# Attention on one core: output projection from high and low halves in three f16 products, the clip moved to GpSimd, and a new order and bank cycle for all engines

### What does this kernel compute?

```python
q = (queries @ Wq.T + bq).reshape(b, nq, H, D_K)...          # 16 batches, 128 tokens, 16 heads of 64
k, v = ...                                                    # the same from ctx
g = relu(einsum('bnmd,hd->bhnm', emb, Wg) + bg)               # emb: sin/cos of 100*log(clip(|d|, 1e-3)) of the boxes
a = einsum('bhqd,bhkd->bhqk', q, k) / sqrt(D_K)
mn = softmax(log(clip(g, 1e-06)) + a, axis=-1)
out = einsum('bhqk,bhkd->bqhd', mn, v).reshape(b, nq, H * D_V)
x = x + out @ Wo.T + bo                                       # 1024 -> 128
```

### Which lines change?

1. The weights of the output projection are kept as f16 high and low halves (times 64). The preparation still makes the f32 weights for the bias row, so it evacuates those two groups twice on ACT and makes two low halves on DVE.
2. In each slot the turned attention is copied to f16 by ACT (before: f32), DVE makes its low half from PSUM (two new operations in a slot), and the output projection is 24 f16 products in place of eight f32 ones. It waits for the low half. The residual scales by 1/4096.
3. The clip of the geometry arguments is done by POOL in place of DVE (one for each batch).
4. The order of work in a slot changes on PE, ACT, DVE and POOL, and so does the cycle of the PSUM banks: k and q of the next batch are projected first in the slot, ahead of the scores.

```diff
--- before.py
+++ after.py
@@ -193,7 +193,7 @@
     buf = dict(
         xT2=sb("xT2", [P, 2, B, P], F16, scope),
         wT2=sb("wT2", [P, 3, 2, CH, P], F16, scope),
-        woT=sb("woT", [P, CH, P], F32, scope),
+        woT2=sb("woT2", [P, 2, CH, P], F16, scope),
         kron2=sb("kron2", [P, 2, H0, GN], F16, scope),
         spin=sb("spin", [P, B, P], F16, scope),
         spun=sb("spun", [P, QUARTERS, H0, P // SIDES], F16, scope),
...
@@ -227,6 +227,7 @@
         return steps["spent"][-1]
 
     raw = sb("raw", [P, 4, CH, P], F32, scope)
+    woT = sb("woT", [P, CH, P], F32, scope)
     xn = sb("xn", [P, B, P], F32, scope)
     box = sb("box", [P, B, 4], F32, scope)
     place = sb("place", [P, B, 4], F32, scope)
@@ -303,6 +304,8 @@
 
         if n < 4:
             return ctxT2[:, 0, 4 * n:4 * n + 4], ctxT2[:, 1, 4 * n:4 * n + 4], 1.0
+        if n >= 14:
+            return woT2[:, 0, 4 * n - 56:4 * n - 52], woT2[:, 1, 4 * n - 56:4 * n - 52], W_UP
         if 8 <= n < 12:
             return xT2[:, 0, 4 * n - 32:4 * n - 28], xT2[:, 1, 4 * n - 32:4 * n - 28], 1.0
         k, half = divmod(n - 4, 2) if n < 8 else (2, n - 12)
@@ -413,8 +416,9 @@
             nc.scalar.copy(emb2[:, 0, 0], wave[:, 0]).then_inc(emb_hi, 1)
             for n in range(6, 14):
                 evacuate(n)
-            evacuate_wo(14)
-            evacuate_wo(15)
+            for n in (14, 15):
+                evacuate_wo(n)
+                evacuate(n)
             for c in range(CH):
                 spun_high(c)
 
@@ -622,7 +626,7 @@
                                    op0=ALU.mult, op1=ALU.add).then_inc(spin2_ready, 1)
             dve.wait_ge(bias_psum, 1)
             v.tensor_scalar(biasT[:], psA[:, 3, 0:3 * CH], W_UP, None, ALU.mult).then_inc(biasT_ready, 1)
-            for n in range(6, 14):
+            for n in range(6, 16):
                 low_half(n)
             for c in range(CH):
                 if c == 4:
...
@@ -755,7 +759,7 @@
     att = sb("att", [P, 2, H0, DK], F32, scope)
     spin_now = sb("spin_now", [P, 2, P], F16, scope)
     place_now = sb("place_now", [P, P + 2 * NG], F32, scope)
-    attT = sb("attT", [P, CH, P], F32, scope)
+    attT2 = sb("attT2", [P, 2, CH, P], F16, scope)
 
     def bank(name):
         return scope.enter_context(nc.psum_tensor(name, [P, HG, P], F32))
@@ -764,9 +768,10 @@
     psG = [scope.enter_context(nc.psum_tensor(f"psG{z}", [P, PAIR, P // SIDES], F32)) for z in range(SIDES)]
     psS = [bank("psS0"), bank("psS1")]
     aux = [bank("aux0"), bank("aux1"), bank("aux2")]
-    psM = [[aux[0], aux[1]], [aux[2], aux[1]]]
+    psM = [[aux[0], aux[2]], [aux[1], aux[2]]]
+    psP = [aux[1], aux[2]]
+    psO = aux[1][:, 0]
     first_q1, first_k1 = (psG[z][:].rearrange("p a m -> p (a m)").rearrange("p (j m) -> p j m", m=P) for z in range(SIDES))
-    psO = aux[0][:, 0]
 
     pool_gate = sem("pool_gate")
     qp_psum, q_ready, kp_psum, k_ready, vp_psum, vhi_ready, v_ready = (
@@ -774,8 +779,8 @@
     max_psum, negmax_ready, score_psum, prob_ready, geo_psum, gprob_ready, gphi_ready, gplo_ready = (
         sem(n) for n in ("max_psum", "negmax_ready", "score_psum", "prob_ready", "geo_psum", "gprob_ready",
                          "gphi_ready", "gplo_ready"))
-    pv_psum, rsum_ready, att_ready, attT_psum, attT_ready, op_psum, x1_ready, stat_ready = (
-        sem(n) for n in ("pv_psum", "rsum_ready", "att_ready", "attT_psum", "attT_ready", "op_psum",
+    pv_psum, rsum_ready, att_ready, attT_psum, attT_hi, attT_lo, op_psum, x1_ready, stat_ready = (
+        sem(n) for n in ("pv_psum", "rsum_ready", "att_ready", "attT_psum", "attT_hi", "attT_lo", "op_psum",
                          "x1_ready", "stat_ready"))
     dist_ready, square_ready, clip_ready, log_ready, turns_ready, whole_ready, frac_ready = (
         sem(n) for n in ("geo_dist_ready", "geo_square_ready", "geo_clip_ready", "geo_log_ready", "geo_turns_ready", "geo_whole_ready",
@@ -875,6 +880,12 @@
                 gated()
                 nc.gpsimd.tensor_tensor(arg[:, par], arg[:, par], arg[:, par], ALU.mult).then_inc(square_ready, 1)
 
+            def clip(g, par):
+                pool.wait_ge(square_ready, g - 1)
+                gated()
+                nc.gpsimd.tensor_scalar(flat(arg[:, par]), flat(arg[:, par]), least2[:, 0:1], 0.0, ALU.max,
+                                        ALU.add).then_inc(clip_ready, 1)
+
             def log_cycles(g, par):
                 pool.wait_ge(log_ready, g - 1)
                 after(pool, frac_ready, g - 3)
@@ -890,29 +901,34 @@
             spin_of(0, 0)
 
             def slots(b, par, quarter):
-                if par == 0 and made(b + 2):
+                even, odd = par == 0 and made(b + 2), par == 1 and made(b + 1)
+                if even:
                     if known(b, 0):
                         distance(b + 2, 0)
+                    square(b + 2, 0)
                     distance(b + 3, 1)
-                    square(b + 2, 0)
-                elif par == 1 and made(b + 1):
+                if odd:
                     log_cycles(b + 1, 0)
-                    if made(b + 3):
-                        distance(b + 3, 0)
-                if par == 0 and made(b + 2):
+                if even:
                     square(b + 3, 1)
+                if odd and made(b + 3):
+                    distance(b + 3, 0)
                 low_gprob(b, 0)
                 low_gprob(b, 1)
                 if not known(b, B - 1):
                     spin_of(b + 1, 1 - par)
+                if even:
+                    clip(b + 2, 0)
+                if odd:
+                    log_cycles(b + 2, 1)
+                if even:
+                    clip(b + 3, 1)
+                if odd:
+                    low_emb(b + 1, 0)
                 if par == 0:
                     low_emb(b + 1, 1)
-                elif made(b + 1):
-                    log_cycles(b + 2, 1)
                 low_gprob(b, 2)
                 low_gprob(b, 3)
-                if par == 1 and made(b + 1):
-                    low_emb(b + 1, 0)
                 if known(b, 0):
                     for t in range(4):
                         add_bias(t)
@@ -1015,7 +1031,9 @@
 
             def out_part(into, chunks):
                 for c in chunks:
-                    mm = mm_(into, attT[:, c], woT[:, c], start=(c == 0), stop=(c == CH - 1))
+                    for a_part, w_part in ((0, 0), (0, 1), (1, 0)):
+                        mm = mm_(into, attT2[:, a_part, c], woT2[:, w_part, c], start=(c == 0 and a_part + w_part == 0),
+                                 stop=(c == CH - 1 and a_part == 1))
                 return mm
 
             def out_proj():
@@ -1039,85 +1057,88 @@
                 first, last = known(b, 0), known(b, B - 1)
                 nxt = 1 - par
 
+                if not last:
+                    if first:
+                        pe.wait_ge(negmax_ready, 2)
+                    after(pe, v_ready, 2 * b)
+                    k_proj(b + 1, 0, aux[2])
+                    pe.wait_ge(q_ready, 2 * b + 2)
+                    q_proj(b + 1, 0, aux[0])
                 after(pe, prob_ready, UN * b)
                 scores(par, 0)
                 pe.wait_ge(q_ready, 2 * b + 2)
                 pe.wait_ge(k_ready, 2 * b + 2)
-                if first:
-                    pe.wait_ge(negmax_ready, 2)
+                if not last:
+                    pe.wait_ge(k_ready, 2 * (b + 1) + 1)
+                else:
+                    pe.wait_ge(v_ready, 2 * b)
+                after(pe, x1_ready, b - 1)
                 maxima(par, 1)
-                less_maxima(b, 0)
-                if not last:
-                    after(pe, x1_ready, b - 1)
-                    k_proj(b + 1, 0, aux[0])
-                if not first:
-                    wait_pv(b - 1, 2)
-                    pv(nxt, 2)
-                if not last:
-                    pe.wait_ge(negmax_ready, UN * b + 3)
-                    q_proj(b + 1, 0, aux[2])
                 after(pe, emb_lo_odd if par else emb_lo_even, b + 1 if par else b)
                 after(pe, gprob_ready, UN * b)
                 pe.wait_ge(spin_ready, b + 1)
                 geometry(b, par, quarter, 0)
+                less_maxima(b, 0)
+                if not first:
+                    wait_pv(b - 1, 2)
+                    pv(nxt, 2)
+                pe.wait_ge(negmax_ready, UN * b + 3)
+                v_proj(b, 0, psP[0])
+                if not last:
+                    pe.wait_ge(q_ready, 2 * (b + 1) + 1)
+                    pe.wait_ge(negmax_ready, UN * b + 4)
+                    maxima(nxt, 0)
                 pe.wait_ge(prob_ready, UN * b + 2)
                 scores(par, 1)
-                if not last:
-                    pe.wait_ge(k_ready, 2 * (b + 1) + 1)
-                else:
-                    pe.wait_ge(x1_ready, b - 1)
-                v_proj(b, 0, aux[0])
                 if not first:
                     wait_pv(b - 1, 3)
```

(154 more changed lines are left out.)

### What does the profiler show before the change?

The page is one execution under the profiler, slowest core; times in us unless marked ns, Lnnn a source line. Parts: engine busy times, 40 slices in busy tenths (PEclk is TensorE's granted clock), DMA queues, the critical chain, the costliest instruction groups (busy, mean ns, idle before and its releaser), DMA issues. The chain is left out here.

```text
span 515.0 us, 14922 instructions
## 1 busy us (share of the span) xinstructions
PE 415.2 (81%) x5703; PEld 316.8 (62%) x5715; DVE 395.2 (77%) x942; ACT 360.1 (70%) x676; POOL 285.5 (55%) x327
## 2 busy tenths in 40 slices
PE   6337887999999999999998574462999318999996
PEld 5226777888888888888886421250555214566664
DVE  7986586898888888898988598863677787666665
ACT  4586595989899898989884477743888435655553
POOL 3542686757677767767452145035898430667562
PEclk9767998999999999999999955755555557999999
DMA  8400700000000000000000061014000000000000
GB/s 201 134 1 1 181 2 3 1 3 3 3 0 0 2 3 1 0 0 3 4 3 1 3 99 26 0 30 110 3 3 2 2 0 1 0 3 22 22 17 26
DMA packets 19251, 11.83 MB, mean 23 GB/s; under 512 B 10064, under 2 KB 17128, under 8 KB 19192
## 3 DMA queue, kind: packets, MB, share of 16 engines
q1 hardware_dynamic: 18220, 10.07, 8.6%
q0 software_dynamic: 384, 0.60, 0.6%
q10 hardware_dynamic: 588, 0.36, 0.3%
HBM read 6.64 MB, written 1.05 MB: 15 GB/s over the span
## 5 line engine op out<-in xcount | busy, mean ns | idle before, releaser
L852 POOL TENSOR_TENSOR gprob<-gprob 128x512 f16<-128x512 f32 x64 | 76.4, 1210 | 56.2 <-ACT gprob L1148 56.1
L2194 POOL TENSOR_TENSOR inter<-inter 128x512 f16<-128x512 f32 x30 | 34.7, 1157 | 23.7 <-ACT inter L2246 23.7
L1148 ACT CAST gprob<-gprob 128x512 f16<-128x512 f32 x64 | 38.0, 617 | 14.0 <-DVE gprob L1235 14.0
L1235 DVE SCALAR_TENSOR_TENSOR gprob<-psG,prob 128x512 f32<-128x512 f32 x64 | 41.1, 683 | 6.2 <-issue 3.8
L1227 DVE TENSOR_REDUCE negmax<-aux 128x4 bf16<-128x512 f32 x64 | 41.6, 683 | 2.3 <-PE aux L960 1.7
L1932 POOL TENSOR_TENSOR cmat<-cmat 128x512 f16<-128x512 f32 x32 | 39.7, 1265 | 4.8 <-ACT cmat L2006 4.8
L2239 ACT ACTIVATE act_g<-psEG 128x512 f32<-128x512 f32 x32 | 19.1, 597 | 30.7 <-PE psEU L2361 30.2
L2324 DVE TENSOR_TENSOR prod<-act_g,psEU 128x512 f32<-128x512 f32 x32 | 22.0, 687 | 23.1 <-ACT act_g L2239 22.9
L1129 ACT ACTIVATE qT<-aux,biasT 128x128 f32<-128x128 f32 x124 | 35.4, 373 | 4.9 <-PE aux L937 4.9
L1172 ACT ACTIVATE prob<-psS 128x512 f32<-128x512 f32 x64 | 34.9, 602 | 4.6 <-PE psS L978 4.5
L1005 PE MATMUL psV<-vx,gprob 128*128 128x65 f16 x768 | 34.3, 195 | 4.5 <-issue 2.0
(11 more groups left out here) (367 smaller groups left out, 1186.6 us busy)
## 6 DMA issues: line engine op xcount, KB each, us to landing
kS<-ctxT SPq DMA_DIRECT2D x24, 64.0 KB, 2.3
out_dram<-x_sb SPq DMA_DIRECT2D x4, 256.0 KB, 2.4
qS<-qT SPq DMA_DIRECT2D x12, 64.0 KB, 2.9
raw<-in_L_xattn_Wq_dram SPq DMA_DIRECT2D x1, 512.0 KB, 10.2
raw<-in_L_xattn_Wk_dram SPq DMA_DIRECT2D x1, 512.0 KB, 6.9
raw<-in_L_xattn_Wv_dram SPq DMA_DIRECT2D x1, 512.0 KB, 6.9
raw<-in_L_xattn_Wo_dram SPq DMA_DIRECT2D x1, 512.0 KB, 6.5
w<-in_L_ffn_w_dram SPq DMA_DIRECT2D x2, 256.0 KB, 3.0
```

The source lines that it names most:

```text
L852: nc.gpsimd.tensor_tensor(side(gprob2[:, pair, 1], z), side(gprob[:, pair], z), side(gprob2[:, pair, 0], z), ALU.subtract).then_inc(gplo_r ...
L1148: nc.scalar.copy(side(gprob2[:, pair, 0], z), side(gprob[:, pair], z)).then_inc(gphi_ready, 1)
L1235: v.scalar_tensor_tensor(out=side(gprob[:, pair], z), in0=psG[z][:], scalar=1e-6 * G_UP, in1=side(prob[:, pair], z), op0=ALU.max, op1=ALU. ...
L2194: nc.gpsimd.tensor_tensor(inter2[:, ring, 1], inter[:, ring], inter2[:, ring, 0], ALU.subtract).then_inc(lo_ready, 1)
```

### How long did it take before?

| | |
|---|---|
| time, median of 3 | 517.16 us (517.08 to 519.4) |
| the profiled execution: time, span | 516.8 us, 515.0 us |
| busy in the span: PE, DVE, ACT, POOL | 81%, 77%, 70%, 55% |
| attention loop in the trace | about 50 to 293 us |
| PE busy, 134 to 242 us | 106.5 of 108 us |
| DVE busy, ACT busy, 134 to 242 us | 94.2 us, 96.3 us |

### Faster or slower?

New time over old: 1.0257, so slower.

The changed kernel takes 531.32 us against 518.26 us: the ratio is 1.0257, with a 95% interval of 1.0221 to 1.0294. It is slower by 13.1 us.

What follows compares the result with a forecast made beforehand. The prediction took PE to bound the attention loop, with DVE or ACT next. Its terms, -6.8 us in the loop, +1.3 preparation and +0.5 tail, summed to -5.0 us: 512.2 us, range 507.0 to 519.0.

Steps and rivals of the forecast that it cites:

- PE bounds the loop, and 24 f16 products save it 0.65 us in a slot: Attention loop: PE is busy for 13.03 and 13.90 us in two slots; the output projection falls from 1.99 to 1.34 us.
- Two middle slots of 13.4 and 13.9 us, from which the period falls to 13.2 us: Attention loop: slot lengths read from two profile windows; a period near 13.2 us saves 6.8 us over 15 slots.
- POOL has room for the clip: Attention loop: POOL, busy for at most 11.0 us in a slot, can take the clip that held DVE for 0.70 us.
- DVE gains only 0.68 us a slot and comes to 12.6 of 13.2 us: DVE in each slot: two low halves of 0.69 us come, one 0.70 us clip goes, giving about 12.6 us.
- The new order realises 0.45 of the 0.65 us: Work order in each slot: with PE and DVE both near full, 0.45 of PE's 0.65 us saving shortens the period.
- Preparation 1.3 us, tail 0.5 us: Costs outside the loop: extra ACT evacuations and DVE low halves add 1.3 us before; the last batch's low half adds 0.5 us.
- The strongest way to the other side: DVE evacuates banks late, PE waits 0.6 us more per slot, time 520 us; slower by over 0.5% had chance 0.19.

### Why was the prediction wrong?

The prediction said 512.2 us, faster by 1%; the kernel took 531.32 us against 518.26 us and so became slower by 2.57% (ratio 1.0221 to 1.0294).

**The main cause** is the clip on POOL. It takes 2.00 us there, nearly three times what it took on DVE (0.70 us), and two of them in one slot make POOL late with the turns of the next batch (a geometry argument in cycles, which DVE needs). DVE, in its new order, has the fraction that reads them ahead of its second maxima, and PE's next group waits for those maxima. With the clip put back on DVE and all else as changed, the kernel took 520.8 us in place of 531.3 us: 10.5 us of the loss of 13.1 us. In the trace of the changed kernel DVE stands for about 1.2 us before that fraction in each odd slot, and PE for up to 0.9 us behind it; a pair of slots takes 29.56 us against 28.25 us before. With a multiply and add on POOL in the clip's place, which leaves the maximum out and takes 0.62 us, it took 521.5 us: the length of the instruction is what counts. With the fraction moved behind DVE's second weighing of the scores and the clip left at 2 us, it took 524.2 us: more than half of the way from POOL to PE runs through this one place.

Point by point:

- *PE bounds the loop, and 24 f16 products save it 0.65 us in a slot.* The size was right. In the timeline the group holds PE for 1.32 us against 1.99 us before. That it becomes time was wrong: with the clip back on DVE, a pair of slots takes 28.27 us, against 28.25 us before, and with the multiply and add 28.12 us. Hardly anything of 1.3 us in a pair came through.
- *Two middle slots of 13.4 and 13.9 us, from which the period falls to 13.2 us.* This was a misreading of the kernel before. The window of 13.4 us leaves out the first 0.95 us of its slot. From residual to residual an odd slot takes 14.36 us and an even one 13.91 us, so the period before was 14.13 us, and DVE was busy for 12.93 us in the odd slot and not for 12.2.
- *POOL has room for the clip.* This is the step that failed most. It took the room from two windows (7.6 and 11.0 us busy in 13.4 and 13.9 us) and gave the clip no price on POOL. Two clips of 2.00 us, both in the even slot, are 4.0 us on top of 11.0 us in a slot of 13.9 us. POOL's work moved into other places, and even so it was busy for 13.40 of 13.80 us, and what stood in its order behind the clips came late. The rows of before have no maximum on POOL, but two nearby prices:

```profile
...
L869 POOL TENSOR_SCALAR arg<-place_now 128x128 f32<-128x128 f32 x44 | 19.1, 448 | 2.3 <-POOL place_now L865 2.3
...
L882 POOL TENSOR_SCALAR turns<-arg 128x512 f32<-128x512 f32 x11 | 6.8, 618 | 1.0
```
  Four of the first, which add and multiply by two columns, take 1.73 us in the timeline for the 512 columns of a clip, and the turns, a multiply and add with two numbers, take 0.62 us. Either could have been a price, 0.6 or 1.7 us, and even the upper one turned out low.
- *DVE gains only 0.68 us a slot and comes to 12.6 of 13.2 us.* This averages over two slots that differ. Both clips stood in the even slot, so the odd slot gives up nothing and gets two low halves of 0.68 us: 12.93 + 1.36 = 14.3 us by the rows, in a slot that took 14.36 us before. With the clip back on DVE it is busy for 13.51 of 13.97 us in an odd slot and its instructions stand end to end. The kernel with the clip on DVE took 520.8 us, and 515.8 us with the two low halves taken away besides; a pair of slots fell by 0.53 us, from 28.27 to 27.74 us. That is a part of where PE's saving went, and whether the work of the low halves counts or the wait for them isn't shown. The other part is not settled: PE's weight loads still wait for DVE's low half of v and for maxima, 3.8 us from 134 to 242 us.
- *The new order realises 0.45 of the 0.65 us.* This was a guess without a row. With only the projection changed, and the low halves placed in the old order, PE waited for them in every slot and the kernel took 535.9 us; with the new order as well (and the clip on DVE) it took 520.8 us. So the new order makes the faster product bearable. What it is worth with the f32 product isn't shown, as no run had that.
- *Preparation 1.3 us, tail 0.5 us.* The first projection of the loop starts at 50.95 us against 50.41 us, so 0.5 us. From the fifteenth residual to the last takes 7.15 us against 7.53 us before. Both terms were too large, and neither matters beside the second slot, which the prediction left out: four bias additions on POOL, 4.94 us, stand ahead of the turns, and DVE now asks for those early. PE stood for 5.9 us there, and 4.9 us of it are left with the clip on DVE, where the first residual comes 4.0 us later than before and the last one 4.8 us. That the bias additions cause it is read from the trace; no run moved them.
- *The strongest way to the other side.* The prediction saw PE waiting for DVE's evacuations and 520 us. PE did wait for DVE, but mostly because DVE waited for POOL. Its 19% for slower, and 519 us as the top of the range, came of looking at DVE's load and not at whom DVE waits for.

The sum as the profiles have it, changed kernel against before, up to the last residual of attention: 5.3 us up to the first residual, 6.5 us in the five pairs from the second to the twelfth, 0.8 us in the other slots, 12.7 us in all with rounding. The span grew by 14.4 us. The 1.7 us behind attention are in code that the change doesn't touch, and that stretch varies as much: it took from 223.0 to 225.3 us in the profiles of all eight kernels.

The Trainium skill, page GPSIMD Engine Reference, section 4.1 Engine selection, has an elementwise operation with one input at roughly line rate on GpSimd, and recommends VectorE for it. The multiply and add agrees (0.62 us on POOL against a mean of 0.6 to 0.9 us, by kernel, for one on DVE); the maximum doesn't (2.00 us, and 1.92 us with a number, against 0.52 us for the clip on DVE in the run that put it back). The measurement decides.

The other half of the cause, that maxima whose input was ready waited behind a fraction whose input wasn't, is in the trace of the changed kernel as about 1.2 us of DVE in each odd slot. The Trainium skill, page TensorE: Matmul & The Clock Gate, section Architectural detail: the array is 16× 32×32, not 1× 128×128, says of the queues of ACT and DVE that they are strict first in, first out. The trace agrees: the maxima's input was there at 138.7 us, and they started at 141.32 us, behind the fraction.

### What carries over to other kernels?

An operation moved to another engine needs that engine's own price, from a row with the same operation and not only the same shape; room in a busy share is no price. Count it slot by slot and not on average, from windows that hold whole slots. Then follow who reads what stands behind it in the receiving engine's order, because a consumer placed early in a third engine's order passes the delay on to work that was ready. And a product made faster on PE by splitting its input in halves moves work to the engine that makes the halves: if that engine is nearly full in one slot, the saving can vanish whole, as it did here.

### What did the hardware show that was not expected?

- On POOL, an f32 tile of 128x512 takes 0.62 us for multiply and add with two numbers, 1.92 us for maximum and add with two numbers, and 2.00 us with the floor from a column. On DVE the clip took 0.70 us before and 0.52 us in the changed order.
- In the changed kernel, 24 f16 products of 128 columns hold PE for 1.30 to 1.32 us at a granted clock of 1.00, where eight f32 products of the same size held it for 1.98 to 1.99 us before.
